# Two-layer transformer kernel, attention: the closing of the next unit's maxima at step 34 of 40 in place of step 37

### What is the reference?

```python
c_kv = x @ W_kv_down
k_rope = _rotary_apply(c_kv @ W_k_rope, cos, sin)
k = (c_kv @ W_k_up).reshape(Bb, Tt, NH, HD)
v = (c_kv @ W_v_up).reshape(Bb, Tt, NH, HD)
q = (x @ W_q).reshape(Bb, Tt, NH, HD)
q_rope = _rotary_apply(x @ W_q_rope, cos, sin)
scores = jnp.einsum('bqhd,bkhd->bhqk', q, k)
scores = scores + jnp.einsum('bqr,bkr->bqk', q_rope, k_rope)[:, None]
scores = scores / scale
scores = jnp.where(causal[None, None], -jnp.inf, scores)
w = jax.nn.softmax(scores, axis=-1)
attn = jnp.einsum('bhqk,bkhd->bqhd', w, v).reshape(Bb, Tt, D_MODEL)
```

### Which lines change?

`M_END` falls from 37 to 34. The 56 pairs that belong to the next unit are shared out over steps 11 to 33 (15 to 33 in the first unit), and the closing with its transpose and its four DMAs follows at step 34. `share` places them by the width of the steps. Their number, their order and their operations stay, and so does all else.

```diff
@@ -523,7 +523,7 @@
 
     REST_END = 9
     FIRST_END = 13
-    M0, FIRST_M0, M_END = REST_END + 2, FIRST_END + 2, 37
+    M0, FIRST_M0, M_END = REST_END + 2, FIRST_END + 2, 34
 
     def width(p):
         _, qb, j = PAIRS[p]
```

### What did one profiled run look like?

How to read it: one execution, slowest core, us unless ns; L and a number is a source line. 1 busy time by engine, 2 the same in 40 slices (tenths; PEclk the granted TensorE clock), 3 DMA queues, 4 the chain that set the end, 5 groups by cost and what they waited for, 6 DMA issues and landing times. The chain is left out here.

```text
span 2249.1 us, 33869 instructions
## 1 busy us (share of the span) xinstructions
PE 1707.3 (76%) x12260; PEld 827.2 (37%) x12260; DVE 1213.2 (54%) x3100; ACT 817.6 (36%) x1114; POOL 234.8 (10%) x264
## 2 busy tenths in 40 slices
PE   4774278999999999999996455105777778899978
PEld 3332012333333333333332322102332244899556
DVE  4675687887878787778840143202444445100366
ACT  0331044566656665656675024001332313000133
POOL 1001392000000000000000200550000000000011
PEclk8897589999999999999998766557888969999989
DMA  5235941302122121303001400128778700674011
GB/s 178 88 115 150 166 136 50 74 23 65 32 55 41 51 45 32 65 25 71 25 25 39 155 3 1 70 87 138 136 124 136 112 6 0 218 235 149 1 38 47
DMA packets 140113, 180.35 MB, mean 80 GB/s; under 512 B 73985, under 2 KB 111010, under 8 KB 134690
## 3 DMA queue, kind: packets, MB, share of 16 engines
q1 hardware_dynamic: 126848, 133.97, 26.2%
q0 software_dynamic: 12032, 42.07, 5.4%
q10 hardware_dynamic: 1090, 2.36, 0.3%
HBM read 107.32 MB, written 57.85 MB: 73 GB/s over the span
## 5 line engine op out<-in xcount | busy, mean ns | idle before, releaser
L858 ACT ACTIVATE at_pr<-ps 128x1024 f32<-128x1024 f32 (+3 forms) x640 | 548.9, 894 | 359.9 <-PE ps L798 231.7
L892 DVE TENSOR_REDUCE at_mx<-ps 128x1 f32<-128x512 f32 x768 | 488.7, 685 | 171.8 <-PE ps L748 162.1
L795 PE MATMUL ps<-at_sq,at_sk 64*128 64x512 f16 (+3 forms) x2560 | 344.8, 348 | 22.3 <-DMA at_sq<-at_mr 18.3
L748 PE MATMUL ps<-at_sk,at_sq 64*128 64x512 f16 (+3 forms) x1280 | 236.5, 366 | 114.2 <-DMA at_vl<-d_va 43.2
L774 PE MATMUL ps<-at_pr,at_vl 128*32 128x512 f32 (+3 forms) x2560 | 300.5, 541 | 0.1
L889 DVE CUSTOM_DVE_ANT_0 at_seen<-ps,later 128x384 bf16<-128x384 f32 (+3 forms) x512 | 229.9, 487 | 5.5 <-issue 3.8
L798 PE MATMUL ps<-bq,bk 64*128 64x512 f16 (+3 forms) x1280 | 224.5, 347 | 0.0
L1383 PE MATMUL ps<-ex_xt,ex_w 128*128 128x512 f16 x276 | 90.6, 497 | 176.2 <-DMA ex_xt<-d_rows 114.9
L748 PEld LDWEIGHTS ps<-at_sk,at_sq 64*128 64x128 f16 x1280 | 62.0, 93 | 410.6 <-DVE at_mx L892 218.8
L1414 ACT ACTIVATE ex_hf<-ps,ex_bias 128x512 f32<-128x512 f32 x92 | 58.3, 684 | 299.7 <-PE ps L1383 299.7
L795 PEld LDWEIGHTS ps<-at_sq,at_sk 64*128 64x128 f16 x2560 | 112.3, 95 | 128.1 <-ACT at_pr L858 35.7
(11 more groups left out here) (231 smaller groups left out, 1925.7 us busy)
## 6 DMA issues: line engine op xcount, KB each, us to landing
mi_tz<-d_z SPq DMA_DIRECT2D x32, 1024.0 KB, 5.1
ex_w<-d_w SPq DMA_DIRECT2D x23, 768.0 KB, 9.7
d_rows<-at_nil POOLq DMA_DIRECT2D x32, 379.5 KB, 2.9
d_va<-pj_va SPq DMA_DIRECT2D x8, 1024.0 KB, 3.9
at_vl<-d_va SPq DMA_DIRECT2D x8, 1024.0 KB, 12.8
d_o<-at_oc POOLq DMA_DIRECT2D x32, 256.0 KB, 2.3
at_pw<-in_w POOLq DMA_DIRECT2D x24, 256.0 KB, 3.1
d_w<-at_ph POOLq DMA_DIRECT2D x24, 256.0 KB, 2.4
```

Source lines behind the costliest of these rows:

```text
L748: ins = pe.matmul(ps[:, MAXB + (slot + r) % RING, 0:hi_ - lo], sq[half[r], b, i, 0, qb * P:(qb + 1) * P], sk[half[r], b, i, 0, lo:hi_], st ...
L795: pe.matmul(ps[:, 2 * f + r, off:CH], sk[half[r], b, f, part, k], sq[half[r], b, f, part, q], start=part == 0, stop=False)
L858: act.activation(pr[:, n % 2, f, :, off:CH], ps[:, 2 * f:2 * f + 2, off:CH], ACT.Exp, scale=INV_SCALE).then_inc(exp_done[f], 1)
L892: ins = dve.tensor_reduce(dst, src, AX.X, ALU.max)
```

### How long did it take before?

| | before |
|---|---|
| median of 3 | 2258.56 us (2251.51 to 2262.45) |
| the profiled execution | 2250.74 us, its span 2249.1 us |
| PE busy | 1707.3 us (76%) |
| DVE busy | 1213.2 us (54%) |
| ACT busy | 817.6 us (36%) |
| of 410 to 1128 us (718 us): PE, DVE, ACT busy | 671.20, 568.40, 438.70 us |
| TensorE clock granted in that stretch | 1.00 of full speed |

### What happened to the run time?

The kernel needs nearly the same time, 0.26% more.

| | before | after |
|---|---|---|
| median of 42 | 2255.29 us (2247.53 to 2265.51) | 2261.25 us (2254.29 to 2266.68) |
| ratio, 95% interval | | 1.0026 (1.0018 to 1.0034) |
| span of the profiled execution | 2249.1 us | 2261.7 us |
| of it, up to the last exponential of the attention | 1217.1 us | 1224.7 us |

The kernel became 6 us slower, 0.26%. 5.0 us of the difference come after the attention, in code that the change leaves alone.

What follows compares the result with a forecast made beforehand. TensorE was taken to set the attention's pace, and VectorE's freeing of banks that of steps with three pairs. The sum 22.4 - 11.3 - 6, about +5 us, gave 2262 us, range 2248 to 2275 us.

Steps and rivals of the forecast that it cites:

- The moved pairs: Attention, steps 11 to 33: four pairs in each of seven units at about 0.8 us each, 22.4 us added.
- The lighter tail: Attention, steps 34 to 38: without the pairs 0.9 us less a unit, 6 us less in seven.
- The wait at the unit's start: First scores of the seven later units: the wait for the shifts' DMA goes entirely, 11.3 us less.
- The strongest way to the other side: Steps 11 to 33: moved pairs fall into steps with slack, 0.3 us each, 8.4 us in all; kernel near 2250 us.

### Why was the prediction right, and where a term was mis-sized?

The forecast was 2262 us, a small loss of 5 us; measured were 2261.25 us and a loss of 6 us. It was a sum of three terms: the cost of the pairs moved to earlier steps, a lighter tail of the unit, and the wait for the shifts at the unit's start, which goes. The direction and the main cause were right. That the sum met the medians within 1 us is partly luck: the cost was put 3.0 us too high and the gain 4.7 us.

**The moved pairs: forecast +22.4 us, found +19.4 us.** This is the main cause of the measured outcome. Four pairs a unit, five in the first, left steps 34 to 36 for earlier ones. With the pairs moved alone and the closing left at step 37, the kernel was 0.50% slower than before (1.0050, 1.0031 to 1.0069). The price of 0.8 us a pair was taken from a step with three pairs (3.58 us) less one with two (2.78 us). In the trace the six later units paid 2.42 us each, 0.6 us a pair. The first paid 4.9 us, about 1 us a pair: it has only the 19 steps from 15 on to share the pairs over, 15 of them with three or four. (The trace shows 6.4 us there, but 1.6 us of them lie in front of the first moved pair, in 3.5 us at 0.52 of TensorE's clock.) The forecast counted seven equal units, and its too high price hid that.

The forecast said that the pairs go where VectorE is nearly full. The runs make this sharper. With three pairs in a step, two of them follow the one before by only one half of the scores, 0.65 us of matmuls, while a pair may start only when VectorE has read the first bank of the pair before: 0.69 us a bank, and on the diagonal a read of the accumulator (0.08 us) behind it. With two pairs, each has either the matmuls with V (1.0 us) or both halves of the scores in front of it, and nothing waits. In the seventh unit's step 22, which got a third pair, that brought 0.8 us of waiting and 0.22 us of matmuls. When every reduction was cut to 128 columns, the third pair cost 0.30 us there, and the moved pairs 1.25 us a later unit in place of 2.42 us: closing at step 34 then won 0.7 us in such a unit in place of losing 0.4 us. When only the reductions off the diagonal were cut, the moved pairs still cost 2.50 us and the unit lost 0.9 us. So in that kernel half of their cost came from the reductions on the diagonal. In the kernel with full reductions, how much of the whole each kind of pair carries was not measured.

**The lighter tail: forecast -6 us, found -5.6 us.** Steps 34 to 38 got 0.72 us shorter in each later unit and 1.25 us in the first. Pairs were cheap there: with the four taken out and the closing left in place, these steps lost 1.06 us in each later unit, 0.27 us a pair, near the 0.22 us of its matmuls. The closing costs 0.34 us more at step 34, where TensorE's transpose waits for VectorE's reduction over the key chunks (0.27 us in the seventh unit), than at step 37.

**The wait at the unit's start: forecast -11.3 us, found -6.6 us.** This term was mis-sized, and twice. The row of waits (10.1 us, six times) was taken for six of the seven unit starts, and 1.20 us of the seventh were added; but that 1.20 us is one of the six. And one of the six, the longest with 3.5 us, was no wait for the DMA, though the profile puts it down to it. Before, at the start of the fourth unit:

```profile
655.83 3.13 SPq L716 DMA_DIRECT2D at_sq<-at_mr  x4
...
661.95 1.03 PE L795 MATMUL ps<-at_sq,at_sk 64*128 64x512 f16 x4 [3.54 <-DMA at_sq<-at_mr]
```

The DMAs were issued 6.1 us before those scores, while at the eighth unit's start, where the wait is a true one, the scores came 3.8 us after the issue. With the closing at step 34 the same unit start still pauses for 3.5 us, now named "issue". A wait put down to a DMA that would have landed anyway goes nowhere when the DMA comes earlier. Without it, 10.1 - 3.5 = 6.6 us were to be had. The five starts with a true wait won 6.9 us, the two with a pause lost 0.3 us between them (-0.67 and +0.94 us), together the 6.6 us found. A 3.3 us wait named "issue" in the trace of before was the second pause of this kind. The right sum was +19.4 - 5.6 - 6.6 = +7 us for the trace, which shows +9 us with the 1.6 us of the low clock and 0.2 us in steps 0 to 10; the medians say +6.

Both pauses lie where the program's loop over groups of heads goes round, at the starts of the fourth and sixth unit, and the queue of instruction loads (q8; the profile does not name its engine) is active just then. The DMA view (packets, MB, share of 16 engines) of the kernel after, 895 to 901 us, around the start of the sixth unit:

```profile
q8 instruction: 2, 0.03, 3.3%
```

This queue moves a packet now and then through the whole attention, in the traces of all seven kernels 6.6 to 22 us apart. Only at these two turns do three follow one another within 5.5 us; in an equal window around the start of the second unit, 430 to 436 us, it has no row. The pause itself, in the timeline:

```profile
895.88 0.64 PE L774 MATMUL ps<-at_pr,at_vl 128*32 128x256 f32 x8
900.24 1.04 PE L795 MATMUL ps<-at_sq,at_sk 64*128 64x512 f16 x4 [3.72 <-issue]
```

The Trainium skill, in "Runtime: NRT & Kernel Launch", section "Instruction fetch mechanics", says that a taken branch whose target is outside the fetched pages has to wait for a fetch by DMA. The traces fit that, with 3.3 to 3.7 us at each turn of this loop in the kernels before and after, and up to 4.2 us in the others. That the loads are the cause was not tested by a run of its own.

The strongest way to the other side was that the moved pairs would fall into steps with slack at 0.3 us each. That is what happens when all reductions are short: 0.30 us for the third pair of step 22, and the sign turns.

### What carries over to other kernels?

Work that is moved from one stage to another is priced where it lands and where it leaves, and by its spacing. Here a pair could follow the one before after 1.2 us, or 1.35 us behind one on the diagonal. With 1.0 us of other matmuls between them it cost nothing but its own 0.22 us; with 0.65 us between them TensorE waited 0.3 to 0.5 us. Before a wait is entered as a gain, look at each of its occurrences: one much longer than the others, here 3.5 us among waits of 1.2 to 1.5 us, can have another cause and stay, as this one did. And before the steps of two single traces are compared, look at the granted clock of each: here it alone made 1.6 us in the first unit.

### What did the runs show of the hardware?

After a pause of 3.7 us at the turn of the loop TensorE was granted less of its clock: in the windows of the kernel after, 0.96 around the pause and 0.62 in the 4 us behind it (us, busy us of PE, PEld, DVE, ACT and POOL, granted clock, DMA share, GB/s):

```profile
895.00:900.00 5.00, 1.51 (x32) 0.72 (x28) 0.00 (x0) 0.85 (x3) 0.00 (x0) 0.96 0.20 65
900.00:904.00 4.00, 3.55 (x26) 1.31 (x28) 1.80 (x7) 1.71 (x2) 0.00 (x0) 0.62 0.01 4
```

The first score matmuls behind it start a double matmul (two matmuls side by side on the two halves of TensorE's rows) every 0.41 us (from 900.24 to 901.06 two of them), against 0.21 us elsewhere: for some microseconds the engine runs at its lower level, 1.2 in place of 2.4 GHz. At the start of the fifth unit of before, behind a wait of 1.3 us, the granted clock was 1.00. A pause did not always cost clock: in the kernel with all reductions short and the closing at step 34, the fourth unit began behind a pause of 3.5 us, and the 4 us after it were granted 1.00. Nor did it take such a pause: in the first unit of the kernel after, the clock was 0.52 for 3.5 us from 339.7 us on, behind waits for VectorE of 0.8 and 0.6 us, and 1.00 at the same step before the change, behind the same waits.
